# Two attentions of a fused vision-text kernel: image 1's tail probabilities scaled on ScalarE, a reordered values product, a 96-row weight load and six more filler matmuls

### Which function is being tuned?

```python
h = patch_tokens(x)                     # 16 image tokens per image
h = concatenate([h, txt], axis=1)       # T = 144 tokens of width 192, 12 heads of 16
h = h + causal_attention(layernorm(h))                     # layer 0
h = h + attention_with_routed_lora(layernorm(h))           # layer 1
h = h + head_mixing_attention(layernorm(h))                # layer 2
h = h + expert_mlp(layernorm(h))                           # 8 routed experts and a shared one
# an attention: softmax(q k^T) v over 144 queries
```

### Which lines change?

For image 1 of layers 0 and 1, VectorE computes only the inverse (`tail_inverse`, placed ahead of image 0's `transposed_b`). ScalarE writes the scaled probabilities into a new tile, `pb_scaled`, between two of its copies, and the diagonal form is made from the unscaled `pb` with the inverse as a third factor (`tail_left`). Layer 2's `w_qkv` is loaded in 96 rows, not 97. In layer 1 the first half of image 0's values projection goes ahead of the wait for the queries. Six fillers are put between the last sums and projections of layer 2.

```diff
+        pb_scaled = sb("pb_scaled", [R, C, T])
+        pb_own = pb[:, 1, :, 128:T]
...
-                    if t.shape[0] == R + 1 and l < 2:
+                    if t.shape[0] == R + 1:
                         sp.dma_start(t[0:R], a[n][0:R]).then_inc(ld_l[l], 16)
...
+            def scaled_tail(l):
+                act.wait_ge(inv_b_ready, l + 1)
+                for c in range(C):
+                    ins = fn(pb_scaled[:, c], pb[:, 1, c, :], ACT.Identity, scale=inv_b[:, 1, c:c + 1])
+                ins.then_inc(pb_ready[1], 1)
...
                 exp_b(l, 1)
                 transposed(l, 1, 1)
+                scaled_tail(l)
                 transposed(l, 1, 2)
...
+            def tail_inverse(l):
+
+                dve.wait_ge(expb_done[1], l + 1)
+                rec(inv_b[:, 1], total_b[:, 1]).then_inc(inv_b_ready, 1)
+
+            def tail_left(l):
+
+                dve.wait_ge(inv_b_ready, l + 1)
+                for c in range(C):
+                    ins = stt(lb[:, 1, c], pb_own[:, c].unsqueeze(2).to_broadcast([R, TB, HC]), inv_b[:, 1, c:c + 1],
+                              head_q[:, :].unsqueeze(1).to_broadcast([R, TB, HC]), ALU.mult, ALU.mult)
+                ins.then_inc(lb_ready[1], 1)
...
-                normalise_tail(l, 0)
+                normalise_tail(l)
                 transposed_a(l, 0, 2)
+                tail_inverse(l)
                 transposed_b(l, 0)
                 factors(l, 0)
-                normalise_tail(l, 1)
+                tail_left(l)
                 factors(l, 1)
...
-                    tr(dst[:, c * R:(c + 1) * R], pb[:, b, c, 0:128], ident[0:R, 0:R])
+                    tr(dst[:, c * R:(c + 1) * R], (pb_scaled[:, c, 0:128] if b else pb[:, b, c, 0:128]),
+                       ident[0:R, 0:R])
...
                 if l == 1:
+                    values_in(l, 0, slice(0, 1))
                     pe.wait_ge(q1_ready, 1)
...
-                values_in(l, 0)
+                values_in(l, 0, slice(l, 2))
...
             mix_project(1, 0)
             mix_project(1, 1)
+            keep_clock(1, 1)
             pe.wait_ge(halves_done, 2)
             sum_values(2, 0, H // 2)
+            keep_clock(1, 1)
             mix_project(2, 0)
+            keep_clock(2, 1)
             pe.wait_ge(halves_done, 3)
             sum_values(2, 1, H // 2)
+            keep_clock(1, 1)
             mix_project(2, 1)
 
 
+            keep_clock(1, 1)
             mean_of_product(3)
```

More of the change, by code:

```diff
@@ L241, in program @@
             sems(n, G) for n in ("pb_ready", "inv_ready", "lb_ready", "pv_done", "o_ready"))
+        inv_b_ready = sem("inv_b_ready")
         proj_done, mean_part, mean_added = sem("proj_done"), sem("mean_part"), sem("mean_added")
@@ L819, in factors, with normalise_tail @@
                 cp(inv_x[:, b], inv[:, b].unsqueeze(2).to_broadcast([128, H, HD])).then_inc(inv_ready[b], 1)
-            def normalise_tail(l, b):
-                dve.wait_ge(expb_done[b], l + 1)
-                step(rec(inv_b[:, b], total_b[:, b]))
+            def normalise_tail(l):
+                dve.wait_ge(expb_done[0], l + 1)
+                step(rec(inv_b[:, 0], total_b[:, 0]))
                 for c in range(C):
-                    ins = ts(pb[:, b, c, :], pb[:, b, c, :], inv_b[:, b, c:c + 1], None, ALU.mult)
+                    ins = ts(pb[:, 0, c, :], pb[:, 0, c, :], inv_b[:, 0, c:c + 1], None, ALU.mult)
                 step(ins)
-                dve.sem_inc(pb_ready[b], 1)
+                dve.sem_inc(pb_ready[0], 1)
                 for c in range(C):
-                    ins = tt(lb[:, b, c], pb[:, b, c, 128:T].unsqueeze(2).to_broadcast([R, TB, HC]),
+                    ins = tt(lb[:, 0, c], pb[:, 0, c, 128:T].unsqueeze(2).to_broadcast([R, TB, HC]),
                              head_q[:, :].unsqueeze(1).to_broadcast([R, TB, HC]), ALU.mult)
-                ins.then_inc(lb_ready[b], 1)
+                ins.then_inc(lb_ready[0], 1)
+            def tail_inverse(l):
[7 more added lines that the diff above has]
+                ins.then_inc(lb_ready[1], 1)
             def transposed_b(l, b):
```

### What does the profiler show before the change?

The page is one execution under the profiler, slowest core; times in us unless marked ns, Lnnn a source line. Parts: engine busy times, 40 slices in busy tenths (PEclk is TensorE's granted clock), DMA queues, the critical chain, the costliest instruction groups (busy, mean ns, idle before and its releaser), DMA issues.

```text
span 199.7 us, 3747 instructions; the slowest of 8 cores (195.0 to 199.7 us)
## 1 busy us (share of the span) xinstructions
PE 185.7 (93%) x1387; PEld 149.6 (75%) x1387; DVE 138.6 (69%) x351; ACT 79.8 (40%) x264; POOL 47.9 (24%) x100
## 2 busy tenths in 40 slices
PE   7894999999979999899999999999999999999992
PEld 2461476686956565667859899867999999999991
DVE  0685357779357557784579999836759987998572
ACT  2040134697114143973531011024437654673430
POOL 6000007998192498920000000000030000000001
PEclk9999699999999999999999999999699999999999
DMA  5999992271600064251000000000000344000001
GB/s 142 259 303 265 292 268 87 67 209 43 233 7 0 0 213 143 81 170 52 2 0 3 0 0 3 0 0 3 0 0 0 92 155 191 3 0 0 3 2 44
DMA packets 7578, 16.66 MB, mean 83 GB/s; under 512 B 1509, under 2 KB 2725, under 8 KB 7560
## 3 DMA queue, kind: packets, MB, share of 16 engines
q1 hardware_dynamic: 7000, 16.08, 26.6%
q10 hardware_dynamic: 560, 0.34, 0.7%
HBM read 16.19 MB, written 0.22 MB: 82 GB/s over the span
## 4 chain that ended last, share of the span: by engine, by line
PE 68%; DVE 16%; DMA 7%; SPq 2%; ACT 2%; issue 2%; POOLq 0%; DVEq 0%
DMA work<-in_wtok 7%; PE ps L1446 4%; PE ps L1449 4%; PE ps L1450 4%; PE ps L1448 4%; PE ps L1447 4%; PE ps L1370 3%; PE ps L1355 3%; PE ps L1197 3%; PE ps L1181 3%; PE ps L1260 2%; PE ps L1088 2%; PE ps L1345 2%; DVE work L325 2%; PE ps L1362 2%; PE ps L1163 2%
## 5 line engine op out<-in xcount | busy, mean ns | idle before, releaser
L1034 PE MATMUL ps<-filler 128*128 128x512 bf16 x73 | 22.8, 429 | 2.4 <-POOL ones_d L371 1.3
L595 ACT ACTIVATE work<-ps 128x288 f32<-128x288 f32 x27 | 11.1, 412 | 25.6 <-PE ps L1450 25.5
L495 ACT ACTIVATE work<-ps,nmax 128x128 f32<-128x128 f32 (+1 forms) x48 | 18.4, 529 | 6.8 <-DVE nmax L801 6.8
L977 DVE TENSOR_TENSOR work<-work,ps 128x288 f32<-128x288 f32 x24 | 10.8, 452 | 8.9 <-ACT work L595 7.4
L1446 PE MATMUL ps<-y_hi,wa_hi 128*128 128x288 f32 x54 | 16.9, 312 | 0.0
L1449 PE MATMUL ps<-y_hi,wb 128*128 128x288 f32 x54 | 16.3, 303 | 0.0
L1448 PE MATMUL ps<-y_hi,wa_lo 128*128 128x288 f32 x54 | 16.3, 302 | 0.0
L1447 PE MATMUL ps<-y_lo,wa_hi 128*128 128x288 f32 x54 | 16.3, 302 | 0.0
L1450 PE MATMUL ps<-y_lo,wb 128*128 128x288 f32 x54 | 16.3, 302 | 0.0
L424 POOL TENSOR_TENSOR work<-work,mean 128x288 f32<-128x288 f32 (+1 forms) x2 | 1.6, 834 | 61.0 <-DVE work L979 61.0
L1034 PEld LDWEIGHTS ps<-filler 128*128 128x128 bf16 x73 | 7.5, 111 | 10.5 <-issue 5.6
(11 more groups left out here) (281 smaller groups left out, 481.4 us busy)
## 6 DMA issues: line engine op xcount, KB each, us to landing
raw_a<-in_wgu_a SPq DMA_DIRECT2D x9, 384.0 KB, 3.7
raw_b<-in_wgu_b SPq DMA_DIRECT2D x9, 384.0 KB, 4.2
work<-in_wtok SPq DMA_DIRECT2D x5, 576.0 KB, 10.2
raw_d<-in_wdn SPq DMA_DIRECT2D x9, 288.0 KB, 6.0
w_qkv<-in_w_qkv SPq DMA_DIRECT2D x2, 432.0 KB
work<-in_tok_x SPq DMA_DIRECT2D x1, 480.0 KB, 3.5
w_qkv<-in_w_qkv SPq DMA_DIRECT2D x1, 436.5 KB
w_out<-in_w_out SPq DMA_DIRECT2D x2, 144.0 KB, 14.2
```

The costliest lines, as they stand in the source:

```text
L495: ins = fn(pa[:, b, hh // HC, 0:KEYS[l], hh % HC], src, ACT.Exp, bias=nmax[:, b, hh:hh + 1], accum_out=total[:, b, hh:hh + 1])
L1034: mm(ps[:, bk, :], full(filler), filler[:, :].unsqueeze(1).to_broadcast([128, 4, 128]), start=True, stop=True)
```

### How long did it take before?

| | |
|---|---|
| time, median | 200.75 us (lowest 199.84) |
| profiled execution: time; span of its slowest core (core 4) | 201.5 us; 199.7 us |
| spans of the other cores | 195.0 to 198.1 us |
| busy on core 4: TensorE, VectorE, ScalarE, GpSimd | 185.7, 138.6, 79.8, 47.9 us |
| TensorE share of the chain that ended last | 68% |
| core 4's granted clock, 138 to 139 us, 140 to 142 us, 143 to 144 us | 1.00, 0.50, 1.00 |
| core 4's granted clock, 20 to 25 us | 0.66 |
| core 3's granted clock, 20 to 25 us, 138 to 145 us | 0.72, 1.00 |

### What was predicted before the run?

TensorE was taken to bound the kernel, apart from short waits for VectorE or ScalarE; -0.7 - 0.1 + 0.3 + 0.85 gave +0.35 us, with the clock -0.6 on average from near 200.4: 199.8 us, range 198.2 to 201.3.

### What happened to the run time?

Faster: a run takes 1.2% less time than it did.

The changed kernel takes 198.72 us in the median against 200.61 before, four executions each; the ratio of the times is 0.988, with a 95% interval of 0.984 to 0.993, so about 1.2% or 2.4 us faster. In each four there is one execution near 214 us, in the changed kernel's with one core at a granted clock of 0.896; such executions are left out of this ratio and of what follows. The profiled execution took 198.42 us, and its slowest core is now core 1.

A forecast was written before the change was run, and what follows sets the result against it.

The forecast's parts named there:

- The forecast for unchanged clock: Whole kernel with the clock left as it was: -0.7 - 0.1 + 0.3 + 0.85, or +0.35 us.
- The load "is not waited for": Layer 2's weights loaded in 96 rows: claimed that nothing waits for this load; no term in the sum.
- The values projection, -0.7 us: Layer 1: half the projection fills TensorE's 0.70 us wait; first scores some 0.4 us later, everything behind about 0.7 earlier.
- The tail, -0.1 us in layer 0 and +0.3 in layer 1: Image 1's tail: 0.1 us gained in layer 0; in layer 1 the inverse awaits its sum, delaying a copy about 0.3.
- The fillers, +0.85 us: Layer 2's last sums: of six fillers two fall into waits for ScalarE, four stand on the path and cost 0.85 us.
- The clock, -1.6 us with a chance of a little over one half: Start of expert stage: if fillers prevent the fall to 0.50, slowest core gains 1.6 us; chance a little over one half.

### Why was the prediction partly right?

The main cause of the 1.2% is not what the forecast rested on, the clock of the expert stage. Three parts shorten TensorE's path up to layer 2, by 0.7 to 0.8 us each at unchanged clock, and the fillers give 0.76 us of that back. The parts are the values projection moved into a wait (0.8 us net), image 1's tail taken off VectorE (0.32 + 0.36 us) and the 96-row load (0.2 to 1.0 us by core, 0.7 in the mean once the 0.12 us that the reordering adds there is counted). On cores whose clock did not fall, the way from layer 0's first scores to the issue of the last store went from 165.2 to 164.0 us in the mean. The forecast for unchanged clock was +0.35 us; it got its small gain from a clock that the fillers were to hold, and they did not. The forecast time, 199.8 us in 198.2 to 201.3, held the measured 198.7 by a step that failed: the number was luck.

**The load "is not waited for": this step failed.** The forecast gave the 96-row load of layer 2's `w_qkv` no gain. Nobody on the path waits for that load, but in 97 rows it holds up what is queued behind. Before the change GpSimd waited 4.4 to 9.4 us, on all eight cores, for the third expert's weights; then it split them beside VectorE's small steps of layer 1's norm and router, which lie on the path. On core 4 four steps of the norm took 0.33 to 0.53 us instead of 0.16; on cores 1 and 2 the norm escaped, and a step of the router took 0.69 instead of 0.35. The kernel before on core 4, busy time by stretch, with the granted clock, DMA share and GB/s last, and then its GpSimd timeline:

```profile
46.00:48.00 2.00, 1.97 (x35) 1.78 (x36) 1.93 (x8) 0.97 (x2) 1.92 (x5) 1.00 0.07 28
```

```profile
54.28 0.50 POOL L407 CAST wa_hi<-raw_a 128x384 fp32r<-128x384 f32 x1 [4.85 <-DMA raw_d<-in_wdn]
```

A DMA share of 0.07 with 28 GB/s amounts to one of 16 engines (1/16 is 0.06), while expert weights asked for from 40.20 to 41.07 us have not all arrived. In the kernel after, core 1, nothing moves in the same two microseconds:

```profile
46.00:48.00 2.00, 1.97 (x35) 1.65 (x35) 1.97 (x8) 1.25 (x5) 1.92 (x5) 1.00 0.00 0
```

With 96 rows no core waits there, and the stretch from layer 0's end to layer 1's first scores is 14.02 us on all cores. With the 97-row load alone put back it was 14.35 to 14.96, and core 2 showed 0.07 and 28 GB/s again from 48 to 50 us. The Trainium skill's page "DMA: Bandwidth & Descriptors", section "Why a DMA increments its semaphore by 16 and not by 1", says that such a load runs on the largest number of engines up to 16 that divides its leading dimension; 97 is prime, which makes one, and the trace agrees (0.07 of the engines' time). On the steps beside GpSimd, the Trainium skill's page "SBUF — State Buffer", section "Who interferes with whom", says that a VectorE instruction with two SBUF inputs contends with a GpSimd instruction that reads SBUF; the trace agrees: with the old load `rt<-rs` took 0.50 us beside GpSimd's casts, and `rt<-rt,ps`, with one operand in PSUM, 0.15.

**The values projection, -0.7 us: right in mechanism, a little too small.** Half of the projection was to fill TensorE's 0.70 us wait for the queries. The first scores come only 0.12 us later, not 0.4, since nearly the whole half fits into the wait; from them to the first values product it is 0.9 us less. With this part alone undone, the two stretches together were 1.1 to 1.25 us longer on six cores of eight and the ratio to the kernel before was 0.992 instead of 0.988; some 0.4 us of that belongs to the tail, as follows.

**The tail, -0.1 us in layer 0 and +0.3 in layer 1: the gain was mis-sized, and the loss was priced in an order that the change does away with.** The forecast took TensorE to be hardly waiting for image 1's diagonal form. The trace before already has it waiting there with its weight loads, 0.56 us in layer 0 and 0.28 in layer 1 (core 4):

```profile
49.59 0.41 PEld L1236 LDWEIGHTS ps<-const,work 96*96 96x96 f32 x4 [0.56 <-DVE work L830]
...
90.05 0.41 PEld L1236 LDWEIGHTS ps<-const,work 96*96 96x96 f32 x4 [0.28 <-DVE work L830]
```

With only this part undone it waits 0.57 and 0.28 us, and with the change not at all: the tails are 0.32 and 0.36 us shorter. The +0.3 us assumed that VectorE would reach the inverse before the exponentials' sum was complete. With the values projection put back behind the queries it does, and waits 0.11 to 0.44 us on seven cores of eight. With the projection ahead VectorE itself comes late: its diagonal form for image 0 (L840) then runs beside GpSimd's splitting and takes 1.00 us (core 4) in place of 0.42 (core 7, projection put back). The sum is complete at 82.56 us and the copy ahead of the inverse ends at 82.79, so the inverse costs 0.1 us at most. Two terms of the sum were read from one timeline and added, but moving the one changed what the other meets.

**The fillers, +0.85 us: right,** 0.76 measured on every core, with and without the rest of the change.

**The clock, -1.6 us with a chance of a little over one half: this step failed.** The fillers were to keep the clock from falling to 0.50 at the start of the expert stage. In the profiled executions it fell there on 5 of 8 cores after the change and 3 before, on 6 of 8 with the fillers alone, and on 4 and 5 of 8 with everything but the fillers. Over all profiles that is 17 of 40 cores with the fillers, from 1 to 6 of 8 in a profile, and 12 of 24 without: no effect is shown. A fall there costs 1.0 us to the end, not the 1.6 us that I read from the difference of cores 3 and 4. Those two differed in more than the fall: 14.96 against 15.05 us ahead of layer 1's scores, and 0.5 us in when layer 0 began.

**From 1.2 us in the stretches to 2.4 us in the time.** The time is that of the slowest core, and before, that was core 4 with nearly everything against it. Its 199.7 us against core 1's 196.6 after add up as follows: -0.31 and -0.36 (tails), -1.03 (load, less the reordering's 0.12), -0.95 (values) and +0.76 (fillers) make -1.89 us. No fall at the expert stage gives another -0.9, and an earlier start of layer 0 -0.4. The last two are chance as far as the runs show: that the change makes such combinations rarer was not shown, and the mean granted clock over the timed cores, 0.990 and 0.992 in two sets before and 0.993 in three executions after, does not decide it.

The mean span of the eight cores, over the executions that the ratios use, is less open to that chance. Beside thirteen executions of the kernel before (196.8 us) the change without its fillers took 194.8 us (four) and the fillers alone 197.7 (ten): -2.0 and +0.9, each to about 0.2, together -1.1 us, near the 1.2 of the stretches. Beside ten others of the kernel before (197.6 us) the change without its fillers took 194.7 (two); the whole change with the 97-row load put back took 196.1 (two), with the values projection put back 196.5 (seven), with the tail put back 196.0 (four). The whole change did not run beside these. Estimated at 194.7 + 0.8 there, it makes the three parts worth some 0.6, 1.1 and 0.5 us, each to about 0.4.

**What the same contention still costs.** Layer 1's stretch from first scores to first values product is 16.9 us on most cores and 16.1 to 16.3 on 11 of 40, over the five profiles that have the values projection ahead. The difference begins in VectorE's four products `qbd<-q,const`, whose inputs lie in SBUF: two of them take 0.55 us or more beside GpSimd's casts of the fourth expert's weights, and 0.24 where the casts come later. In the kernel after, core 4 and then core 2:

```profile
72.52 1.51 DVE L728 TENSOR_TENSOR qbd<-q,const 96x96 f32<-96x96 f32 x4
...
72.94 0.50 POOL L410 CAST wa_hi<-raw_a 128x384 fp32r<-128x384 f32 x1 [0.17 <-POOL wb L399]
```

```profile
72.79 0.86 DVE L728 TENSOR_TENSOR qbd<-q,const 96x96 f32<-96x96 f32 x4
...
73.87 0.50 POOL L410 CAST wa_hi<-raw_a 128x384 fp32r<-128x384 f32 x1 [0.83 <-DMA raw_d<-in_wdn]
```

So 0.5 to 0.8 us of the same kind is left on most cores. No run here takes it away.

### What carries over to other kernels?

A transfer that nobody waits for can still set the end, through what is queued behind it: look at the DMA share while an engine off the path waits for a load, and at what that engine will then run beside. A wait read from a timeline holds for the order of that timeline: when two parts of a change touch the same stretch, ask whether one changes the other's wait or cost before adding them up. Give a load a leading dimension that splits over all engines, and send the odd row by itself or not at all. Fillers on the path are a price paid for certain; before they stay, count the falls of the clock on all cores with and without them, in more than one execution.

### What did the runs show of the hardware that was not expected?

- One 436.5 KB load of 97 rows, issued at 20.9 us, went with a single DMA engine's share (0.07, 28 GB/s) still busy from 46 to 48 us, and the 288 KB of expert weights issued behind it at 41.07 us were there only when GpSimd started on them at 54.28. With 96 rows the corresponding weights were ready when GpSimd came for them. SyncE's next issue took 11.9 to 13.6 us on the eight cores with 97 rows, and 0.4 to 1.5 with 96.
- VectorE's steps on 96x3 elements, 0.16 us each, became up to three times as long beside GpSimd's casts of 0.5 us. The router's steps on 96x192 elements, 0.35 us each, lost as much, up to 0.34 us, so a serial chain of small steps loses the most for its length.
- Without those hold-ups the eight cores ran every stretch but one between layer 0's first scores and the router to within 0.02 us of each other, so a stretch cut at the same instructions resolves 0.1 us where the whole time, by the intervals above, resolves about 1 us.
